# Squares of queries and keys moved from ScalarE to GpSimd for batches one to three

## The diff under test

For batches one to three ScalarE copies a pair, signals that the unit bank is free, and then that the copy is there. GpSimd waits for the copy and for the readers of the squares' buffer, and multiplies `qk` by itself. Batch 0 stays as it was. ScalarE's waits for the buffer of the squares move to GpSimd; before the first copy of a batch ScalarE waits until the squares of the batch before are made.

```diff
@@ GpSimd
+            def square(b, g):
+
+                pool.wait_ge(qkv_out, b * QKV_UNITS + g + 1)
+                pool.wait_ge(affn_done, b)
+                if b >= 2:
+                    pool.wait_ge(stored, 16 * NT * (b - 1))
+                nc.gpsimd.tensor_tensor(squares[g], qk[:, g], qk[:, g], ALU.mult).then_inc(squared, 1)
+
...
                 for s in range(BODY):
                     slot_passed(slot_of(b, s))
+                    window, _, ends = window_at(b, s)
+                    if ends and window[0] == "qk":
+                        square(window[1], window[2])
                     if b < B - 1 and s in (S_ALL + 3, S_ALL + 4):
                         cap_gate(b, s - S_ALL - 3)
@@ ScalarE, copy_qk
                 use = unit_use("qk", b, g)
                 if b:
                     act.wait_ge(lo_done, (b - 1) * G + g + 1)
-                if g == 2 and b:
-                    act.wait_ge(affn_done, b)
-                if g == 0 and b >= 2:
-                    act.wait_ge(stored, 16 * NT * (b - 1))
+                    if g == 0:
+                        act.wait_ge(squared, b * G)
                 act.wait_ge(use.full, use.before + 1)
+                if b:
+                    nc.scalar.copy(qk[:, g], use.mem[:]).then_inc(use.free, 1)
+                    act.wait_ge(use.free, use.before + 1)
+                    act.sem_inc(qkv_out, 1)
+                    return
                 nc.scalar.copy(qk[:, g], use.mem[:]).then_inc(qkv_out, 1)
                 nc.scalar.activation(squares[g], use.mem[:], ACT.Square).then_inc(use.free, 1)
                 act.wait_ge(use.free, use.before + 1)
```

## What the kernel has to compute

```python
def _affinities(tokens, positions, directions, scales, dir_strength):
    tok_sq = jnp.sum(tokens * tokens, axis=-1)
    pos_sq = jnp.sum(positions * positions, axis=-1)
    tp = jnp.einsum('bhsd,hnd->bhsn', tokens, positions)
    dist2 = tok_sq[..., None] - 2.0 * tp + pos_sq[None, :, None, :]
    ...
q = heads(hidden_states @ Wq); k = heads(hidden_states @ Wk); v = heads(hidden_states @ Wv)
...
qa = _affinities(q, positions, directions, scales, ds)
ka = _affinities(k, positions, directions, scales, ds)
...
x = x + attn(cond(x, fside, fside, w, u, cond_512), ...)
x = x + ffn(cond2(x, fside, fside, w2, u2, cond_512), weight, bias)
```

## Baseline

| what | value |
|---|---|
| time, median of 3 runs | 808.03 us (807.8 to 808.46) |
| the profiled execution: time, span | 809.21 us, 807.5 us |
| busy: TensorE, VectorE, ScalarE, GpSimd | 681.7, 590.4, 424.8, 91.0 us |
| pairs: copies (L1034), x15 | 15.1 us, mean 1008 ns |
| pairs: squares (L1035), x15 | 8.2 us (x8) and 7.2 us (x7), mean 1029 ns |
| GpSimd sum of 128 x 512 (L560), x32 | shortest 1263, median 1627, longest 2112 ns |
| VectorE fold of 128 x 512 (L1316), x32 | shortest 665, median 681, longest 1710 ns |

### Its profile

The page is one execution under the profiler, slowest core; times in us unless marked ns, Lnnn a source line. Parts: engine busy times, 40 slices in busy tenths (PEclk is TensorE's granted clock), DMA queues, the critical chain, the costliest instruction groups (busy, mean ns, idle before and its releaser), DMA issues. The chain is left out here.

```text
span 807.5 us, 8646 instructions
## 1 busy us (share of the span) xinstructions
PE 681.7 (84%) x2970; PEld 295.6 (37%) x2970; DVE 590.4 (73%) x846; ACT 424.8 (53%) x611; POOL 91.0 (11%) x75
## 2 busy tenths in 40 slices
PE   2448869888988988889998997799998997899996
PEld 1224433233333345333333344333333354333344
DVE  3878777876857578987867678978858678856623
ACT  4446354545545453774655454765655454544643
POOL 3142111100000020310000020320000010100000
PEclk9979989789989999899999999899999999899999
DMA  9410340204031320240331320240321320133011
GB/s 256 150 52 27 78 117 14 67 26 105 27 79 27 85 73 15 66 103 27 79 98 34 79 78 14 67 104 14 79 68 38 79 65 1 53 79 80 1 40 52
DMA packets 64475, 52.39 MB, mean 65 GB/s; under 512 B 8240, under 2 KB 49456, under 8 KB 64432
## 3 DMA queue, kind: packets, MB, share of 16 engines
q1 hardware_dynamic: 53728, 47.37, 22.8%
q10 hardware_dynamic: 10704, 4.47, 2.2%
HBM read 22.33 MB, written 4.19 MB: 33 GB/s over the span
## 5 line engine op out<-in xcount | busy, mean ns | idle before, releaser
L1429 DVE TENSOR_REDUCE maxima<-scratch 128x1 f32<-128x512 f32 x256 | 169.8, 684 | 78.0 <-PE scratch L684 74.1
L1112 ACT ACTIVATE probs<-unit 128x1024 f32<-128x1024 f32 x128 | 130.3, 1021 | 146.8 <-PE unit L701 131.0
L684 PE MATMUL scratch<-stack 96*128 96x512 f32 x256 | 130.0, 534 | 27.5 <-DVE maxima L1429 21.7
L717 PE MATMUL mix_v<-probs,v_sb 128*32 128x512 f32 x512 | 143.3, 641 | 10.2 <-ACT probs L1112 9.3
L720 PE MATMUL mix_s<-probs,sum_w 128*32 128x512 f32 x512 | 143.3, 641 | 0.0
L560 POOL TENSOR_TENSOR num<-num,kt_sb 128x512 f32<-128x512 f32 x32 | 51.0, 1594 | 606.1 <-DVE num L1292 606.1
L701 PE MATMUL unit<-stack 97*128 97x512 f32 x256 | 104.6, 494 | 7.5 <-ACT v_sb L1052 4.7
L684 PEld LDWEIGHTS scratch<-stack 96*128 96x128 f32 x256 | 48.2, 190 | 132.0 <-DVE maxima L1429 74.7
L701 PEld LDWEIGHTS unit<-stack 97*128 97x128 f32 x256 | 45.3, 199 | 69.3 <-issue 50.9
L633 PE MATMUL unit<-wv_sb,h_all 128*128 128x512 f32 x128 | 66.0, 614 | 0.0
L621 PE MATMUL unit<-h_all,wq_sb 128*128 128x512 f32 x104 | 58.3, 643 | 4.5 <-DVE ratio L1383 2.4
(11 more groups left out here) (191 smaller groups left out, 1010.7 us busy)
## 6 DMA issues: line engine op xcount, KB each, us to landing
stack<-parts SPq DMA_DIRECT2D x192, 128.0 KB, 2.4
f_in<-in_fside_BxSxS SPq DMA_DIRECT2D x32, 256.0 KB, 3.0
x_in<-in_x SPq DMA_DIRECT2D x16, 256.0 KB, 3.9
x_res<-in_x SPq DMA_DIRECT2D x16, 256.0 KB, 2.9
out<-x ACTq DMA_DIRECT2D x16, 256.0 KB, 2.4
wq_sb<-in_L_attn_Wq SPq DMA_DIRECT2D x1, 1024.0 KB, 6.2
wk_sb<-in_L_attn_Wk SPq DMA_DIRECT2D x1, 1024.0 KB, 8.2
ratio<-in_L_ffn_weight SPq DMA_DIRECT2D x1, 1024.0 KB, 9.3
```

What stands on the lines that cost most here:

```text
L684: nc.tensor.matmul(dst[:], head[:, 0, P * t:P * t + P], head[:, 1, :], start=True, stop=True).then_inc(full, 1)
L717: nc.tensor.matmul(mix_v[64 * pr + D * j:64 * pr + D * j + D, :], v_sb[:, t, D * h:D * h + D], probs[:, slot(g, s), j, :], start=(t == 0), ...
L1112: nc.scalar.activation(probs[:, slot(g, s)], use.mem[:], ACT.Exp, scale=SCALE).then_inc(use.free, 1)
L1429: nc.vector.tensor_reduce(maxima[:, g % 2, i:i + 1], use.mem[:], AX.X, ALU.max).then_inc(use.free, 1)
```

## On the chip

New time over old: 1.0073, so slower.

The changed kernel takes 1.0073 of the time before, 95% interval 1.004 to 1.0106: it is slower, by about 5.9 us on 808. The medians are 815.69 us (812.65 to 823.42) and, for the kernel before beside it, 811.98 us (806.18 to 816.74). Single times of both kernels spread by over 1%, so the ratio with its interval (3.2 to 8.6 us) is the figure to use; the medians lie 3.7 us apart, inside it. The two profiled executions, 807.5 and 811.1 us long, differ by 3.6 us. That is a chance figure in part: the kernel after is 2.6 us ahead in the exponential at 174.36 us (171.79 us after), before the first copy that was changed. From there to the end it loses 6.2 us.

What follows compares the result with a forecast made beforehand. TensorE was taken to bound the kernel where the next batch's queries and keys are projected. Stalls of about 5 to 6 us less 3 us gained made a net 2 us slower: 809.8 us, range 804.5 to 813.5 us.

Steps and rivals of the forecast that it cites:

- The mechanism: In the projection windows, GpSimd squares hold up VectorE's two-input operation, and TensorE, waiting for VectorE, loses up to 2 us.
- The gain: TensorE's waits for ScalarE around the copies in three bodies: at most about 5 us, 3 us kept.
- The cost: One VectorE stall in each of three bodies, behind the second pair's copy, about 5 to 6 us in all.
- The square itself: Each full-width square on GpSimd, estimated at 2.5 to 3.3 us from a sum half as wide.
- some 2 us: Stall of VectorE where a GpSimd square starts just ahead of its two-input operation, once in each body.
- the addition: Whole kernel: stalls of about 5 to 6 us against a gain of 3 us, taken as net 2 us slower.
- The strongest way to the other side: VectorE catches up within a step, stalls cost TensorE nothing, 5 us are won, 803 us; faster was given 0.27.

## Afterwards

### Why the prediction was wrong

- **The mechanism was right.** In each body four pairs are projected in four windows, and the prediction said that squares on GpSimd would hold up VectorE there, and that TensorE, which waits for VectorE's row maxima, would lose more than it wins from the early release of the bank. That is the main cause of the measured loss: with GpSimd squaring a single column, and every wait and signal of the change kept, the kernel took 0.9953 of the time before instead of 1.0073; with four unread squares added to the kernel before it took 1.011. So GpSimd's occupation costs 1.2 points, about 9.7 us (the two intervals together leave some 0.7 to 1.7 points), and nothing else in the change costs anything that shows.

- **The gain came out near, in part by luck.** I had counted 5 us at most and kept 3 us in the sum. With GpSimd squaring one column the kernel took 0.47% less than before (0.09 to 0.84), about 3.8 us. The steps of the body of batch one show only 0.5 us of it. Behind each of its first three copies 0.9 us are won, and 0.7 to 0.9 us of that are lost within two steps; behind the fourth nothing is won. Behind the second copy, for one, TensorE no longer waited 1.0 us for the bank, but came to the score tile earlier and waited 1.18 us for a row maximum there instead of 0.23 us. I had the gain lost at the second copy of a body and kept at the others. Where the rest of the 3.8 us comes from is not shown.

- **The cost was mis-sized: this is the step that failed.** The prediction had one stall in each of three bodies, 5 to 6 us in all, where the runs show some 9.7 us. There are three faults in that term.
  - In the first body the stall did not come where I had it. GpSimd waits there for the buffers' last readers before its first square: the copy ended at 176.5 us and the square began at 200.17 us, released by VectorE's division of the queries, after GpSimd had stood idle for 24.98 us. Against the kernel in which GpSimd squares one column the first body loses 0.2 us. The new wait stands in the diff, and I did not follow it.
  - In the other two bodies there are two stalls and not one. I priced VectorE's sum of two operands in the second window (0.68 us, then 2.38 us) and passed over its scan in the first (1.22 us, then 2.87 us), though in the kernel before it too began just behind the end of ScalarE's copy (at 368.15 us, the copy's end at 367.93 us). That makes four stalls of 1.65 to 1.70 us, 6.7 us.
  - TensorE's clock was not in the sum. Behind its wait of 2.85 us it was granted 0.50, the lower level, for 3.0 us, and its work there took twice as long: about 1.5 us more, once in each of two bodies, 3 us. With 6.7 us that is 9.7 us, the size that the runs show. The exponentials bear the terms out one by one: against the kernel with one column squared, the steps behind the first two squares are 1.7 and 3.2 us longer in one body and 1.7 and 3.3 us in the other. That the full stall brings the fall of the clock is borne out by where it comes. In the profiled executions of the two kernels with full squares on GpSimd in the first two windows, all four second windows of these bodies have it; in the four other kernels none of the eight does. How the clock is brought down is not shown.

- **The square itself is shorter than I had it.** From the sums of half the width I worked out 2.5 to 3.3 us; it takes 1.89 us undisturbed and 2.16 us where a VectorE operation with two inputs in SBUF is under way as it begins. The stall was 1.70 us, where I had "some 2 us", and my own length for the square would have given 2.2 to 3.0 us. This error went the other way. So did the addition: 5 to 6 us less 3 us are 2 to 3 us, and I forecast 1.8 us.

- **Which VectorE operations are hit.** Two operations with both inputs in SBUF, the sum and the scan, each ended behind the square, by 0.55 and 1.07 us, somewhat less than their own usual length. A row maximum, which reads PSUM, ran at its usual 0.69 us in the midst of a square in the third window (at 410.61 us, the square from 409.47 to 411.36 us). In the bodies of batches one and two the squares of groups 2 and 3 meet row maxima and, for their last 0.14 us, one scan, which keeps its 1.22 us. With only the squares of these two groups on GpSimd the kernel took 0.9964 of the time before, so they are harmless. The Trainium skill's page "SBUF — State Buffer", section "Who interferes with whom", says that an operation of VectorE with two SBUF inputs contends with a GpSimd operation that reads SBUF, that whoever issues first gets the pair of ports that the two engines share for its whole instruction, and that `tensor_reduce` never contends on this chip. These traces agree: 2.38 us against 0.68 us, 2.87 us against 1.22 us, and 0.69 us for the reduction. Two inputs are not the only case. In the first body a cast with one input in SBUF met the square of group 2 and took 1.26 us instead of 0.69 us, and 1.27 us where only groups 2 and 3 were squared by GpSimd.

- **VectorE did not catch up in time.** The strongest way to the other side was that VectorE makes up for the stalls within a step and 803 us result. In the second window of batch one it was busy for 7.43 of the 7.50 us from 385 to 392.5 us, so there was no idle time in which the stall could be made up.

### What to carry to other kernels

Before moving an elementwise operation to an idle GpSimd, list what VectorE starts within its length, and price every operation there that has two SBUF inputs, scans included, as if it started when GpSimd ends; look at casts from SBUF to SBUF too, as one was held up here. The row maxima, which read PSUM, were not. Move only the instances that fall into VectorE's waits or such reductions: here half of the squares moved gave 0.9964, all of them 1.0073. Check the waits that the moved instance takes along, as they decide when it starts. Where TensorE waits for that VectorE chain, look at the granted clock behind the wait as well, since the wait may cost more than its length.

### What the hardware showed that was not expected

- The same short wait of TensorE leaves its clock alone in one execution and not in another. In the body of batch two a score tile waits 0.94 us for a row maximum in the kernel before and in the one where ScalarE squares groups 0 and 1 again. Before, the granted clock stayed at 1.00 behind it; in the other it was 0.50 from 546 to 550 us, and the next copy came 3.0 us later against the steps around it, though no square had begun there. Windows of that kernel:

```profile
544.00:546.00 2.00, 1.06 (x6) 0.49 (x9) 1.85 (x4) 1.03 (x2) 0.00 (x0) 0.65 0.00 0
546.00:548.00 2.00, 2.00 (x9) 0.38 (x2) 1.29 (x2) 0.00 (x0) 0.00 (x0) 0.50 0.00 0
548.00:550.00 2.00, 2.00 (x4) 0.87 (x4) 0.69 (x1) 0.00 (x0) 0.00 (x0) 0.50 0.00 0
```

  The kernel before has such a stretch as well (0.50 from 597 to 600 us), and so has the kernel with four unread squares, ahead of the first of them (0.50 from 361 to 367 us). A step of up to 3 us that comes and goes like this may be part of why single times of one kernel spread by over 1%; that was not tried.

- A square on GpSimd, both operands the same tensor, takes 1.04 us at 128 x 512 undisturbed, less than the 1.27 us that a sum of two tensors takes there; at 128 x 1024 it takes 1.89 us.
